# Two layers of a graph network: x loaded ahead of the other inputs, masks ahead of output tiles, and token sums in four column groups of the array

### What is the reference?

```python
x = x + gnn0(layernorm(x)) + mix0(layernorm(x)); x = x + ffn0(layernorm(x))   # layer 0
xn = layernorm(x)
x = x + gnn1(xn, edges) + mix1(xn)
x = x + ffn1(layernorm(x))          # one expert of 16, picked from the mean of all tokens

def mix1(x):                        # 8 heads of 64
    q, k, v = split(x @ W_qkv.T + b_qkv)
    q, k = sigmoid(q), sigmoid(k)
    i = sum(q * sum(k, tokens), 64);       o = sum(k * sum(q, tokens), 64)
    i_hat = sum(q * sum(k / o, tokens), 64); o_hat = sum(k * sum(q / i, tokens), 64)
    vw = v * softmax(o_hat, tokens)
    kv = einsum('bshd,bshe->bsde', k, vw)  # per token, over its heads
    return ((q / i) @ kv * sigmoid(i_hat)) @ W_out.T + b_out
```

### What was edited?

The head: edges, constants and x are issued first (x in 112 and 13 rows), the key and value weights only when both halves of x are there, the zero fills behind those weights. The statistics of x's first half stand ahead of the plan, those of the second half and its chain in windows 1 and 3. The token sums of head h go to partitions 32 (h mod 4), from a stationary tile of 32 columns in which a head's two sums repeat; heads h and h + 4 accumulate in the same group. All work on the rows now spans 128 partitions, and a spread reads four rows of its head's group. In the batches the masks come ahead of the output tiles on DVE, the roots and columns ahead of the copies on ACT, and four turns in place of two are woven in ahead of the tail.

```diff
+EVEN = 112
-        select = sb("select", [2 * H, H, P], F32R)
+        select = sb("select", [P, 6, P], F32R)
 # SP
+                    sp.wait_ge(s_x[1], 32)
                     sp.dma_start(w_kv[:], blocks(t["L0_mix_w_qkv"])[:, :, D:3 * D]).then_inc(s_kvw_in, 16)
...
+                    sp.wait_ge(s_kvw_in, 16)
                     sp.wait_ge(s_zero, 1)
 # DVE
+                    def half_stats(c):
+                        dve.wait_ge(s_x[c], 32)
+                        for i in range(c * HALF, (c + 1) * HALF):
+                            ins = norm_stats(dve, 0, i)
+                        chain(ins)
+                        norm_variance(c)
...
+                    half_stats(0)
                     dve.wait_ge(s_edge_t, 1)
...
-                    for c in range(2):
-                        dve.wait_ge(s_x[c], 16)
-                        for i in range(c * HALF, (c + 1) * HALF):
-                            ins = norm_stats(dve, 0, i)
-                        chain(ins)
-                        norm_variance(c)
-                    for c in range(2):
-                        norm_rstd(dve, chain, 0, c)
+                    norm_rstd(dve, chain, 0, 0)
...
+                        if w == 1:
+                            half_stats(1)
+                        if w == 3:
+                            norm_rstd(dve, chain, 0, 1)
 # ACT
-                        act.dma_start(x_res[:, c * HALF:(c + 1) * HALF],
-                                      t["x"].rearrange("(t p) d -> p t d", p=TP)[:, c * HALF:(c + 1) * HALF]).then_inc(s_x[c], 16)
+                        tiles = slice(c * HALF, (c + 1) * HALF)
+                        for rows in (slice(0, EVEN), slice(EVEN, TP)):
+                            act.dma_start(x_res[rows, tiles], t["x"].rearrange("(t p) d -> p t d", p=TP)[rows, tiles]).then_inc(s_x[c], 16)
 # mixer 1
-                                ins = nc.tensor.matmul(bank[0:H2, at, 0:w], sw2[:, h * H2:(h + 1) * H2], qk[:, h, a:a + w],
-                                                       start=h == 0, stop=h == H - 1)
+                                ins = nc.tensor.matmul(bank[32 * (h % 4):32 * (h % 4) + 32, at, 0:w], sw2[:, 32 * h:32 * h + 32], qk[:, h, a:a + w],
+                                                       start=h < 4, stop=h >= 4)
...
+                            rows = slice(32 * (h % 4), 32 * (h % 4) + 4)
-                                    ins = nc.tensor.matmul(banks3(h % 2)[:, 2 * c:2 * c + r, 0:CW], select[:, h], part[:, a:a + w],
+                                    ins = nc.tensor.matmul(banks3(h % 2)[:, 2 * c:2 * c + r, 0:CW], select[rows, KB + h // 4], part[rows, a:a + w],
...
-                            V.reciprocal(inv[:, a:a + w], bank[0:H2, at, 0:w]).then_inc(s_inv, 1)
+                            V.reciprocal(inv[:, a:a + w], bank[:, at, 0:w]).then_inc(s_inv, 1)
 # batches, TensorE
+                    def turns_with(i):
+                        return {7: (0, 1), 8: (2,), 9: (3,)}.get(i, ())
-                                if i >= HALF + 2:
-                                    norm_turn(pe, 3, i - HALF - 2, norm_rows)
+                                for k in turns_with(i):
+                                    norm_turn(pe, 3, k, norm_rows)
-                        for i in range(2, NT):
+                        for i in range(HALF - 1, NT):
                             norm_turn(pe, 3, i, norm_rows)
 # batches, DVE
                         for n in range(NB):
-                            for i in tiles_after(n - 1):
-                                out_tile(i)
                             dve.wait_ge(s_pm, n + 1)
...
                             nc.vector.tensor_copy(vg_sb[0:GW, n % 2], bank[0:GW, 2 + n % 2, 0:BATCH * HD]).then_inc(s_vgc, 1)
+                            for i in tiles_after(n - 1):
+                                out_tile(i)
```

More of the change, by code:

```diff
@@ L298, in build @@
             iota = scratch("iota", [P, WC], F16)
-            select_f = place("select_f", [2 * H, H * P], 76 * K)
+            select_f = place("select_f", [P, 6 * P], 76 * K)
             zeros16 = scratch("zeros16", [P, P], BF16)
@@ L336, in _ @@
                         sp.dma_start(edge_i[:, n], t[name].rearrange("(u e) -> u e", e=QT * TP)).then_inc(s_edges, 16)
-                    for dst, src in ((ident, t["c_ident"]), (ones, t["c_ones"]), (iota, t["c_iota"]),
-                                     (smallc, t["c_small"]), (before, t["c_before"]), (steps_c, t["c_steps"])):
+                    for dst, src in ((ident, t["c_ident"]), (ones, t["c_ones"]), (steps_c, t["c_steps"]),
+                                     (smallc, t["c_small"]), (before, t["c_before"]), (iota, t["c_iota"])):
                         sp.dma_start(dst[:], src).then_inc(s_const, 16)
+                    sp.wait_ge(s_x[1], 32)
                     sp.dma_start(w_kv[:], blocks(t["L0_mix_w_qkv"])[:, :, D:3 * D]).then_inc(s_kvw_in, 16)
@@ L359, in _ @@
                     pool.wait_ge(s_const2, 48)
-                    nc.gpsimd.tensor_copy(select[:], select_f[:].rearrange("k (h p) -> k h p", h=H)).then_inc(s_sel, 1)
+                    nc.gpsimd.tensor_copy(select[:], select_f[:].rearrange("k (h p) -> k h p", h=6)).then_inc(s_sel, 1)
                     for i in range(NT):
@@ L515, in _ @@
                     for c in range(2):
-                        act.dma_start(x_res[:, c * HALF:(c + 1) * HALF],
-                                      t["x"].rearrange("(t p) d -> p t d", p=TP)[:, c * HALF:(c + 1) * HALF]).then_inc(s_x[c], 16)
-                    for c in range(2):
-                        norm_root(act, 0, c)
-                    act.wait_ge(s_sel, 1)
+                        tiles = slice(c * HALF, (c + 1) * HALF)
+                        for rows in (slice(0, EVEN), slice(EVEN, TP)):
+                            act.dma_start(x_res[rows, tiles], t["x"].rearrange("(t p) d -> p t d", p=TP)[rows, tiles]).then_inc(s_x[c], 16)
+                    norm_root(act, 0, 0)
                     for w in range(NW):
+                        if w == 2:
+                            norm_root(act, 0, 1)
+                            act.wait_ge(s_sel, 1)
                         if w < NT:
@@ L1263, in build @@
                 pm_sb = qk[:, 0, 0:2 * BATCH * GW].rearrange("p (q n) -> p q n", q=2)
-                H2, NC = 2 * H, len(CHUNKS)
+                NC = len(CHUNKS)
                 ROW = NT * D
                 assert 4 * N <= ROW and ROW % 32 == 0
-                row_hi, row_lo = (place1(n, [H2, N], i * ROW, F32R) for i, n in enumerate(("row_hi", "row_lo")))
-                ex_hat, sig_hat = (place1(n, [H2, N], i * ROW) for i, n in ((2, "ex_hat"), (3, "sig_hat")))
+                row_hi, row_lo = (place1(n, [P, N], i * ROW, F32R) for i, n in enumerate(("row_hi", "row_lo")))
+                ex_hat, sig_hat = (place1(n, [P, N], i * ROW) for i, n in ((2, "ex_hat"), (3, "sig_hat")))
                 sums, sums2, sw = (sb(n, [P, H], scope=scope) for n in ("sums", "sums2", "sw"))
-                sw2 = sb("sw2", [P, H * (H2 + 2)], scope=scope)
+                sw2 = sb("sw2", [P, 2 * 130], scope=scope)
                 inv = ex_hat
-                mx3, sm3 = (sb(n, [H2, NC], scope=scope) for n in ("mx3", "sm3"))
-                nmax, norm = (sb(n, [H2, 1], scope=scope) for n in ("nmax", "norm"))
+                mx3, sm3 = (sb(n, [P, NC], scope=scope) for n in ("mx3", "sm3"))
+                nmax, norm = (sb(n, [P, 1], scope=scope) for n in ("nmax", "norm"))
                 vg_sb = sb("vg_sb", [P, 2, BATCH * HD], scope=scope)
@@ L1401, in _ @@
                             act.wait_ge(s_mx, c + 1)
-                            nc.scalar.activation(sig_hat[:, a:a + w], bank[0:H2, c, 0:w], ACT.Sigmoid).then_inc(s_sig, 1)
+                            nc.scalar.activation(sig_hat[:, a:a + w], bank[:, c, 0:w], ACT.Sigmoid).then_inc(s_sig, 1)
                         act.wait_ge(s_mx, NC + 1)
                         for c, (a, w) in enumerate(CHUNKS):
-                            nc.scalar.activation(ex_hat[:, a:a + w], bank[0:H2, c, 0:w], ACT.Exp, bias=nmax[:],
+                            nc.scalar.activation(ex_hat[:, a:a + w], bank[:, c, 0:w], ACT.Exp, bias=nmax[:],
                                                  accum_out=sm3[:, c:c + 1]).then_inc(s_ex, 1)
@@ L1425, in place_sums @@
                             chain(V.tensor_copy(sw[:], bank[:, 5, 0:H]))
-                            V.tensor_tensor(sw2[:].rearrange("p (h k) -> p h k", k=H2 + 2)[:, :, 0:2],
-                                            sw[:].unsqueeze(2).to_broadcast([P, H, 2]),
-                                            headmask[:, 0:P:HD].unsqueeze(1).to_broadcast([P, H, 2]), ALU.mult).then_inc(s_lh, 1)
+                            for r in range(2):
+                                ins = V.tensor_tensor(
+                                    sw2[:, 130 * r:130 * r + P].rearrange("p (j q k) -> p j q k", j=4, q=8)[:, :, :, 0:2],
```

(35 more changed lines are left out.)

### What does the profiler show before the change?

How to read it: one execution, slowest core, us unless ns; L and a number is a source line. 1 busy time by engine, 2 the same in 40 slices (tenths; PEclk the granted TensorE clock), 3 DMA queues, 4 the chain that set the end, 5 groups by cost and what they waited for, 6 DMA issues and landing times. The chain is left out here.

```text
span 1326.3 us, 15889 instructions
## 1 busy us (share of the span) xinstructions
PE 1092.1 (82%) x5373; PEld 771.7 (58%) x5373; DVE 577.0 (44%) x1470; ACT 269.3 (20%) x582; POOL 172.1 (13%) x155
## 2 busy tenths in 40 slices
PE   0199999999999308999999999079999999998728
PEld 0055557843443107989899898044778565655426
DVE  3498762045443403453544454464410244633354
ACT  0043222111000103332332242022011113211130
POOL 0000113000000152330330332520000000000000
PEclk9999998999999658999999999589999979987859
DMA  9300004000000454451432450640010000000012
GB/s 302 148 1 2 1 1 144 2 0 0 0 0 1 146 145 166 146 203 40 174 132 83 166 182 32 175 155 0 2 33 0 0 0 0 1 1 1 0 41 78
DMA packets 41151, 89.78 MB, mean 68 GB/s; under 512 B 10331, under 2 KB 11412, under 8 KB 41086
## 3 DMA queue, kind: packets, MB, share of 16 engines
q1 hardware_dynamic: 23858, 49.31, 10.6%
q0 software_dynamic: 15968, 37.05, 8.6%
q10 hardware_dynamic: 1260, 2.56, 0.6%
HBM read 65.46 MB, written 23.41 MB: 67 GB/s over the span
## 5 line engine op out<-in xcount | busy, mean ns | idle before, releaser
L1026 PEld LDWEIGHTS bank<-slot_c,w_sb 128*128 128x128 f32 x1536 | 177.2, 194 | 3.0 <-DVE slot_c L1065 1.2
L1026 PE MATMUL bank<-slot_c,w_sb 128*128 128x128 f32 x1536 | 177.5, 277 | 0.8 <-DVE slot_c L1065 0.8
L1056 ACT ACTIVATE hid<-bank,b_sb 128x128 f32<-128x128 f32 x192 | 70.5, 367 | 204.0 <-PE bank L1026 203.9
L970 POOL TENSOR_TENSOR w_lo<-w_sb,w_hi 128x512 fp32r<-128x512 f32 x64 | 79.9, 1282 | 220.9 <-ACT w_hi L1044 220.9
L1075 DVE CAST hid_hi<-hid 128x128 fp32r<-128x128 f32 x192 | 61.9, 322 | 54.8 <-ACT hid L1056 54.7
L495 PE MATMUL bank<-hot_pair,hot_src 125*125 125x500 bf16 x175 | 49.2, 404 | 37.7 <-DVE hot_pair L437 36.2
L1035 PE MATMUL bank<-w_hi,hid_hi 128*128 128x512 f32 x192 | 77.3, 403 | 0.0
L1035 PE MATMUL bank<-w_lo,hid_hi 128*128 128x512 f32 x192 | 75.1, 391 | 0.0
L1035 PE MATMUL bank<-w_hi,hid_lo 128*128 128x512 f32 x192 | 74.9, 390 | 0.0
L241 PE MATMUL bank<-w_kv,xn_c 128*125 128x512 f32 x160 | 73.0, 599 | 0.0
L1313 PE MATMUL bank<-xn_c,qi 128*128 128x250 f32 x320 | 69.4, 380 | 2.8 <-PEq L1218 2.8
(11 more groups left out here) (302 smaller groups left out, 1835.0 us busy)
## 6 DMA issues: line engine op xcount, KB each, us to landing
w_sb<-in_L_ffn_w POOLq DMA_DIRECT2D x12, 2048.0 KB, 11.0
w_sb<-in_L_ffn_w SPq DMA_DIRECT2D x4, 2048.0 KB, 10.6
slots_x<-zeros SPq DMA_DIRECT2D x14, 512.0 KB, 11.0
slot_r<-slots_x SPq DMA_DIRECT2D x25, 256.0 KB, 2.7
slots_y<-y_sb SPq DMA_DIRECT2D x24, 256.0 KB, 2.0
x_res<-in_x ACTq DMA_DIRECT2D x2, 1250.0 KB
out_x<-x_res SPq DMA_DIRECT2D x10, 250.0 KB
w_kv<-in_L_mix_w_qkv SPq DMA_DIRECT2D x1, 2048.0 KB, 19.6
```

The lines of the kernel that those rows point to most:

```text
L970: nc.gpsimd.tensor_tensor(w2_lo[:, e % 2, f], w2_sb[:, e % 2, f], w2_hi[:, e % 2, f].bitcast(F32), ALU.subtract).then_inc(s_wlo, 1)
L1026: ins = nc.tensor.matmul(hid_p[:, f % 4], w1_sb[:, q, b, f * P:(f + 1) * P], slot_c[:, b], start=b == 0, stop=b == KB - 1)
L1056: nc.scalar.activation(hid[:, f], hid_p[:, f % 4], ACT.Gelu, bias=b1_sb[:, q, f:f + 1]).then_inc(s_gelu, 1)
```

### What were the times without the change?

| what | value |
|---|---|
| time, median of 3 runs | 1332.86 us (1332.67 to 1335.06) |
| profiled execution | 1328.49 us, span 1326.3 us |
| busy: TensorE, DVE, ACT, GpSimd | 1092.1, 577.0, 269.3, 172.1 us |
| TensorE busy in the first 66 us | 8.5 us |
| TensorE busy from 1140 to 1260 us | 100.5 us |
| mean granted clock of TensorE | 0.917 of full speed |

### Faster or slower?

The edit saved 5.0% of the run time.

The changed kernel takes 1263.72 us (median of 4 runs, 1256.42 to 1273.22) against 1332.76 us: a ratio of 0.9497 with a 95% interval of 0.9416 to 0.9579, 69 us less. The forecast was 1281 us between 1266 and 1300: the direction was right and the gain too small, by 17 us. The profiled execution took 1256.42 us with a span of 1254.5 us, 71.8 us shorter than the span of before.

What follows compares the result with a forecast made beforehand. Bounds differed by place: transfers at the head, TensorE's token sums with the vector engine waiting, TensorE's mask waits and turns in the last part and tail. 25 + 16 + 8 + 3 = 52 us gave 1281 us, between 1266 and 1300.

Steps and rivals of the forecast that it cites:

- three terms: Gains summed in the forecast: head 25 us, token sums 14 to 16, batches and tail 8 + 3.
- the token sums: Second layer's mixer: four column groups run four heads side by side, giving back 14 to 16 us.
- the batches: Last part and tail: masks first save some 8 us over ten tiles, two turns fewer 3 us.
- the head: Start of the kernel: first one-hot 30 us earlier, 5 us of it moved into the windows, 25 us remain.
- the reciprocals then stand in line: Token sums: the vector engine's reciprocals, 8.2 us behind the first set, limit that set's gain to 6 us.
- The 8 us: Last part: masks ahead of output tiles should save some 8 us over ten tiles.
- its row: Profile row cited for the last part: TensorE waits about 1.8 us for a mask behind an output tile.
- two turns: Tail: a turn costs 1.07 us plus a 0.76 us wait; two fewer should save 3 us.
- the first times: Head: x and constants by about 16 us, plan at about 25, first one-hot at about 28.
- x alone in the transfer engines: Head: with no other transfers beside it, x and the constants arrive by about 16 us.
- not 5: Head: second half's statistics and chain, 5 us, move into the windows, where the vector engine is the limit.
- The route to slower: x no earlier, column groups one after another, TensorE's clock halved through the spreads: about 1340 us; slower had chance 0.02.

### Why the prediction missed: the right signs, and three terms of the wrong size

The kernel went from 1332.76 to 1263.72 us, where 1281 us (1266 to 1300) was forecast. All three places gained, as forecast; each of the three terms was off: in the profiles the token sums gave 11 us more than forecast and the batches 14, and the head 6 less, which hid part of the miss.

**The main cause of the gain** is that TensorE has less to wait for and less to do in the second layer's mixer: 26.5 us from token sums and spreads, where the sums hold it for 9.1 us in place of 34.7, and 25.4 us from the batches and the tail, where 12.9 us of waits for masks went and with them most of the lowered clock (four stages at 0.74 to 0.91 before; as changed one at 0.74, then three at 1.00). The head brings 19 us more.

**Token sums: the sign was right, and the term was too small.** The forecast put 6 us on the first set and 8 on the second. No run shows these two figures; in their place the first set gave back 8.5 us (from its first product to the first spread, 20.8 to 12.3), and the second 13.0 (30.4 to 17.5, from the product that swaps the sums to the first spread). Four groups ran side by side nearly in full: the first set went from 16.96 to 4.41 us for the same 48 records, 3.8 times, the second from 17.77 to 4.72. With the heads reordered so that pairs of one group follow each other the first set still took 4.46 us, so the gain didn't hang on neighbours going to different groups. That the reciprocals then stand in line was right: the three take 8.1 us, and DVE's wait for the sums ahead of them fell from 11.7 to 3.1 us. Another 5 us came from stretches that the forecast left alone: two neighbouring heads now spread from different rows of the array, and the first two spreads of the second set took 1.89 us, up to the next product, in place of 2.47; that this makes the 5 us wasn't tried.

**Batches: the waits were there, the clock was left out.** The forecast took some 8 us of waits and 3 us for two turns. The 8 us don't follow from its row, as ten waits of 1.8 us would be 18; the trace of before has nine waits for masks, 12.9 us in all, and that of the changed kernel none. But the waits also took the clock down: before, four stages of 20 us behind the first ran at 0.74 to 0.91 of full speed, and as changed three at 1.00. With the masks alone put back behind the output tiles, the stretch grew by 19.5 us to 120.3, with only 10.5 us of waits in it. With products that nothing needs put into those waits, 13.2 us of them, it shrank to 114.7, its first 60 us at full clock and not its first 40: by an estimate about 11 us of the loss was the clock. So the failed step is the price of a wait on TensorE: 1 us of waiting cost about 2 here. The changed kernel hadn't won back all of it: the first 20 us of its stretch ran at 0.74, and in two runs in which they ran at 1.00 the stretch took 96.7 us and not 100.8.

**Head: the first times were close, the reason was wrong, and the moved work cost more.** Constants at 15.7 us, plan at 26.3 and first one-hot at 30.1 stand against 16, 25 and 28 in the forecast. But x alone in the transfer engines, as the forecast had it, is not what it takes: with the weights and fills beside it again, the last window came at 174.1 us, no later than the 175.0 as changed. What x had lacked is transfer engines. In transfers of 125 rows, alone, it moves at 112 to 137 GB/s with 3 tenths of the 16 engines busy, and then other transfers delay it: its second half had come before 25.9 us alone, and beside weights and fills it came at 50.5. Split into 112 and 13 rows, 9 tenths are busy, mostly at 250 to 330 GB/s. The theory of 5 engines for 125 rows and all 16 for 112 agrees with this, by an estimate from the share of x's queue (q10): 30.7% of 16, from 9 to 24 us alone, are about 5, and 81.4%, from 5 to 13 us as changed, are about 13, with the constants' queue at 27.0% beside it. With 125 rows but alone the last window came at 175.6, with 125 rows and not alone at 185.1, against 194.4 before the change. Of the 28.5 us at the first one-hot 9 were lost again in the windows, not 5: from 28.4 us ahead at the first window counted, to 20.6 at the third and 19.3 from the sixth on. The moved statistics and chain make some 5 of them; DVE's waits ahead of its one-hots that end by nothing in the profile ("issue") grew from 5.2 to 9.5 us while the fills ran beside the windows. Why they grew stays open.

**The route to slower** that was named, an idle TensorE ahead of the spreads with its clock halved through them, is real: the idle is there (4.3 us, where DVE finishes the factors). In the profile of the changed kernel it cost little, as the clock of the 20 us behind it is 0.75 against 0.74 before; in three of the six other runs the clock stayed at 0.50 for almost 30 us, and from the first sum to the first scores it took 82 to 83 us and not 74.

### What carries over to other kernels?

Price a wait on TensorE in a stretch of many small waits by the granted clock of the stage, not by the wait alone (here 10.5 us of waits came with 19.5 us of loss): take the stage's rows at full clock as the aim. Before crowding or ordering transfers, see how many transfer engines one of them keeps busy: here 125 rows in one transfer kept 3 tenths busy and 112 and 13 rows 9 tenths, and the split did as much as giving x the engines to itself (last window at 174.1 and 175.6 us). Put products with few output rows in separate column groups, as here with 32 columns each (a set of sums in 4.41 us in place of 16.96); their order in the program then mattered little (4.46 us).

### What else the runs showed

A reciprocal over 500 columns took as long on 128 partitions as on 16 (3.25 and 3.27 us), so spreading the rows over four groups cost DVE's reciprocals nothing.

In three runs the clock stayed down long after an idle, at 0.50 for almost 30 us. The changed kernel's four runs spread over 17 us, with mean granted clocks from 0.910 to 0.921, the lower clocks in the longer runs. In the run with the heads reordered, which does not differ behind its sums, the stretch behind the idle stayed at half clock although TensorE worked nearly all the time; as changed, first, and that run:

```profile
1035.40:1064.00 28.60, 26.17 (x136) 18.42 (x137) 14.27 (x25) 5.96 (x13) 0.00 (x0) 0.77 0.00 1
```

```profile
1035.40:1064.00 28.60, 26.53 (x78) 20.57 (x79) 11.93 (x20) 3.31 (x8) 0.00 (x0) 0.50 0.00 1
```

In the same time 78 products in place of 136; the scores then began at 1105.9 in place of 1097.1, almost 9 us later. About 4 us of that came back in the batches, whose first 20 us then ran at full clock and not at 0.74. The run with the filled waits and the one with x in transfers of 125 rows, alone, show the same half clock (their scores began at 1107.1 and 1107.6), the other profiles don't; what decides it stays open, and it is why single spans are compared here by stretches.
